# Attention with all matmuls in 64-row tiles, transposes by DMA, and weight quantisation in two integer passes

### What is the reference?

```python
xn = _layernorm(x, axis=-1)                       # x: (8, 2048, 1024)
x = x + attn(xn) + ffn(xn)
# attn: 16 heads of 64; q, k, v = xn @ w.T + b
scores = einsum('bthd,bshd->bhts', q, k) * scale
attn = softmax(scores)                            # keys with x[:, :, 0] == 0 masked
out = einsum('bhts,bshd->bthd', attn, v) @ wo_w.T + wo_b
# ffn: h = bit_linear(xn, w1); depthwise conv over 3 rows; silu; bit_linear(h, w2)
# bit_linear: rows of x rounded to 127 levels of their maximum,
#   weights to clip(round(w / mean|w|), -1, 1)
```

### Which lines change?

In the steady part of attention every contraction over 128 rows is split into two matmuls over 64 rows each, which accumulate in the same PSUM slot; scores were in 64-row tiles already. The halves of two jobs in the two banks are placed so that one job uses the upper rows while the other uses the lower ones. The product with V is split likewise, one half in each of two successive steps, and there are 7 instead of 5 buffers of exponentials. The placement of pieces is computed anew, with a limit of 925 ns of TensorE work a step. Projections of V for the later quarters take two key tiles in one job. The 16 quantised tiles of x are transposed by 128 DMAs on the Sync queue and no longer by TensorE and VectorE. Each weight chunk is quantised in two VectorE passes, through a 32-bit integer view of its buffer, where there were three. Evictions come ahead of the stream in a step.

```diff
-NP = 5
+NP = 7
...
+    half_ns = {"k": 216, "q": 216, "v": 109, "t": 118, "m": 60}
+    scores_ns, pv_ns = 216, 123
+            room = limit_ns[step] - scores_ns - pv_ns * len(pv_at[step]) + 8
...
+    def place_evenly():
+        limit_ns = [925] * NSTEP
+        while True:
+            pieces, misses = place_jobs(limit_ns)
+            if not misses:
+                return pieces
+            i = max(i for i in range(HS, min(misses) + 1) if limit_ns[i] == 925)
+            limit_ns[i] = 1115
...
+        def x_transpose(ti, c):
+            q.wait_ge(sem("xq_w"), ti + 1)
+            o = (ti % 2) * 1024 + c * 128
+            q.dma_start(out=xqTv[:, c, ti * 128:(ti + 1) * 128], in_=qbuf[:, o:o + 128],
+                        transpose=True).then_inc(sem("xq_t"), 16)
...
+            now = 2 if len(to_transpose) > 5 else 1
+            for ti, c in to_transpose[:now]:
+                x_transpose(ti, c)
...
+        def half_piece(job, half, p, last):
+            rows = slice(64 * half, 64 * half + 64)
+            if kind in "kqv":
+                mm = project(job, p, rows, first, last)
...
+        def pv_half(g, turn):
+            first = pv_turn[g] == turn
+            if first:
+                pv_ready(g)
+            for qt in range(4):
+                for hh in range(2):
+                    r = (hh + turn) % 2
+                    mm = pv_mm(g, hh, qt, slice(64 * r, 64 * r + 64),
+                               first and g % NT == 0 and qt == 0)
...
+            piece_phase(i, 0)
+            if pv_at[i]:
+                pv_group(i)
+            piece_phase(i, 1)
...
-            elif kind == "x":
-                v.tensor_copy(xqTv[:, 4 * b:4 * b + 4, a * 128:(a + 1) * 128],
-                              ps.rearrange("p (c t) -> p c t", c=4)).then_inc(sem("pq_ev"), 1)
...
-                    v.tensor_scalar(wt, wt, sc, 1.0, OP.mult, OP.min).then_inc(sem("wz"), 1)
-                elif part == 1:
-                    v.wait_ge(sem("wz"), 2 * n + 1)
-                    v.tensor_scalar(wt, wt, -1.0, meff[:, 0:1],
-                                    OP.max, OP.add).then_inc(sem("wz"), 1)
+                    v.tensor_scalar(wt.bitcast(I32), wt, sc, 1.0,
+                                    OP.mult, OP.min).then_inc(sem("wz"), 1)
...
-                    v.tensor_scalar(z8[:, (n % 4) * 1024:(n % 4 + 1) * 1024], wt,
-                                    meffneg[:, 0:1], None, OP.add, saturate=False).then_inc(
-                                        sem("wqv"), 1)
+                    v.tensor_scalar(z8[:, (n % 4) * 1024:(n % 4 + 1) * 1024], wt.bitcast(I32),
+                                    -1.0, None, OP.max, saturate=False).then_inc(sem("wqv"), 1)
...
+        t.wait_ge(sem("xq_t"), 128 * NT)
         mm1(0, 0)
```

More of the change, by code:

```diff
@@ L157, in _build @@
         jobs += head_after[i]
[L159 to L175, removed]
+    strm_items, n_x = [], 0
+    for kind, tiles in (("w", 12), ("z", 4)):
+        for ch in range(NW):
+            strm_items.append((kind, ch))
+            if (ch + 4) * tiles // NW > (ch + 3) * tiles // NW:
+                strm_items.append(("x", n_x))
+                n_x += 1
+        if kind == "w":
+            strm_items += [("m", 0), ("gap", 0)]
@@ new lines, in _build @@
+    assert n_x == NT
+    part_us = {"w": [1.2], "x": [0.8, 1.2, 0.4, 1.6], "m": [0.3], "gap": [10.0],
+               "z": [0.7, 0.7]}
+    evac_us = {"k": 0.65, "q": 0.65, "v": 0.85, "t": 0.65, "m": 1.0}
+    norm_us, step_us = 1.1, 0.92
+    n_half = {"k": 8, "q": 8, "v": 16, "t": 1, "m": 1}
+    half_ns = {"k": 216, "q": 216, "v": 109, "t": 118, "m": 60}
+    scores_ns, pv_ns = 216, 123
+    EVAC_HALF_STEPS = 4
+    FULL = NSTEP - 4
+    pv_turn = {}
+    pv_at = {i: [] for i in range(HS, NSTEP + 1)}
@@ new lines, in _build @@
+    for g in range(HS - 1, NSTEP):
+        if g >= FULL:
+            pv_at[g + 1].append((g, None))
+            continue
+        first = g + 1
+        if g >= NT and g % NT < 4:
+            first = g - g % NT + 4
+        pv_turn[g] = first % 2
+        for i in (first, first + 1):
+            pv_at[i].append((g, i % 2))
+    pv_groups, pv_done, pv_before, piece_turn = HS - 1, {g: g + 1 for g in range(HS - 1)}, {}, {}
+    for i in range(HS, NSTEP + 1):
+        pv_before[i], piece_turn[i] = pv_groups, pv_groups % 2
+        pv_at[i].sort(key=lambda e: e[0])
+        pv_groups += 1 if pv_at[i] else 0
+        for g, turn in pv_at[i]:
+            pv_done[g] = pv_groups
@@ L176, in _build @@
+    earliest, latest = {}, {}
     for it in range(NIT):
         hp, s0 = it // NQB, it * NT
-        big = [("v", (2 * it + m) % NT, 1 + (2 * it + m) // NT) for m in range(2)
-               if 2 * it + m < 3 * NT]
         if hp < NHP - 1:
[L181 to L185, removed]
-        if it >= 1:
-            due[("t", it - 1, 0)] = s0 + 5
@@ L189, in place_jobs @@
[L189 to L193, removed]
-        for step in range(HS, NSTEP):
[L195 to L222, removed]
@@ new lines, in _build @@
+            job = ("k", hp + 1, it % NQB)
+            earliest[job] = max(HS + 1, s0 - (it % NQB) * NT + 1)
+            latest[job] = (hp + 1) * 64 + 4 * (it % NQB) - 4
+        if it >= 2:
+            job = ("q", it, 0)
+            earliest[job] = max(HS + 1, s0 - 3 * NT + 1)
+            latest[job] = s0 - 4
+        if it >= 1:
+            earliest[("t", it - 1, 0)] = s0 + 5
+            latest[("t", it - 1, 0)] = s0 + 14
+    for quarter in range(1, 4):
+        for pair in range(NT // 2):
+            job = ("v", pair, quarter)
+            earliest[job], latest[job] = HS + 1, quarter * 128 + 2 * pair - 2
@@ new lines, in place_jobs @@
+    def place_jobs(limit_ns):
+        pieces = {i: ([], []) for i in range(NSTEP)}
+        wait_list = sorted(earliest, key=lambda jb: latest[jb])
+        free_at, cur, left, misses = [2 * HS + 4] * 2, [None, None], [None, None], []
+        for step in range(HS, NSTEP):
+            room = limit_ns[step] - scores_ns - pv_ns * len(pv_at[step]) + 8
+            for b in range(2):
+                ready = [jb for jb in wait_list if earliest[jb] <= step]
+                if cur[b] is None and free_at[b] <= 2 * step + 1 and ready:
+                    cur[b] = ready[0]
+                    left[b] = [n_half[cur[b][0]]] * 2
+                    bank[cur[b]] = b
+                    wait_list.remove(cur[b])
+            used = [[0, 0], [0, 0]]
+            lanes = ([], [])
+            for b in sorted((b for b in range(2) if cur[b]), key=lambda b: latest[cur[b]]):
+                job = cur[b]
+                cost, total = half_ns[job[0]], n_half[job[0]]
+                while True:
+                    options = []
+                    for phase in range(2 if pv_at[step] else 1):
+                        half = (piece_turn[step] + b + phase) % 2
+                        if left[b][half] and 2 * step + phase >= free_at[b]:
+                            length = max(used[phase][b] + cost, used[phase][1 - b])
+                            length += max(used[1 - phase])
+                            if length <= room:
+                                options.append((length, -left[b][half], phase, half))
+                    if not options:
+                        break
+                    _, _, phase, half = min(options)
+                    lanes[phase].append((used[phase][b], half, job, total - left[b][half]))
+                    used[phase][b] += cost
+                    left[b][half] -= 1
+                if not any(left[b]):
+                    if step > latest[job]:
+                        misses.append(latest[job])
+                    phase = 1 if any(e[2] == job for e in lanes[1]) else 0
+                    n = max(n for n, e in enumerate(lanes[phase]) if e[2] == job)
+                    lanes[phase][n] += ("last",)
+                    cur[b], free_at[b] = None, 2 * step + phase + EVAC_HALF_STEPS
+            for phase in range(2):
+                pieces[step][phase].extend((e[2], e[1], e[3], len(e) == 5)
+                                           for e in sorted(lanes[phase], key=lambda e: e[:2]))
+        misses += [latest[jb] for jb in wait_list]
+        return pieces, misses
@@ L225, in _build, with ends @@
+    def place_evenly():
+        limit_ns = [925] * NSTEP
+        while True:
+            pieces, misses = place_jobs(limit_ns)
[3 more added lines that the diff above has]
+            limit_ns[i] = 1115
     bank = {j: n % 2 for n, j in enumerate(jobs)}
-    step_pieces = place_jobs()
+    step_pieces = place_evenly()
+    def ends(step):
+        return [e[0] for phase in step_pieces[step] for e in phase if e[3]]
@@ L227, in _build @@
     room = []
     for i in range(NSTEP):
-        used = sum(evac_us[j[0]] for j, p in step_pieces[i] if p == last_piece[j[0]])
+        used = sum(evac_us[j[0]] for j in ends(i))
         used += norm_us if i % NT == 1 and i >= NT else 0
-        room.append(1.1 - used)
```

(150 more changed lines are left out.)

90 lines of the change are left out of this document (33 added, 57 removed).

### What did one profiled run look like?

One profiled execution on the slowest core, in us unless ns is written; L12 is line 12 of the kernel. 1 busy time (PEld: TensorE's weight loads), 2 busy tenths in 40 slices (PEclk: granted clock), 3 DMA queues, 4 the chain that ended last, 5 costly groups with the idle time before them and its releaser, 6 DMA issues.

```text
span 1125.6 us, 28290 instructions; the slowest of 8 cores (1120.3 to 1125.6 us)
## 1 busy us (share of the span) xinstructions
PE 1059.7 (94%) x9138; PEld 555.4 (49%) x9138; DVE 847.7 (75%) x1311; ACT 815.0 (72%) x1142; POOL 239.6 (21%) x262
## 2 busy tenths in 40 slices
PE   2799999999999999999879999899999999999998
PEld 1455565555565555555544444444444444444443
DVE  5648888898848888888616878777777777778766
ACT  3789999899999999999995666466666665557100
POOL 3400000000000000000120222343424332432684
PEclk9999999999999999999999999999999999999999
DMA  8777668676626868666662554484444544453362
GB/s 221 204 130 183 179 185 210 181 201 186 185 50 177 197 171 199 194 189 201 150 152 85 158 181 146 147 241 114 149 142 149 152 149 150 144 152 110 111 188 93
DMA packets 84059, 183.05 MB, mean 163 GB/s; under 512 B 24816, under 2 KB 28944, under 8 KB 83920
## 3 DMA queue, kind: packets, MB, share of 16 engines
q1 hardware_dynamic: 79248, 172.52, 52.4%
q0 software_dynamic: 4240, 8.69, 5.7%
q10 hardware_dynamic: 432, 0.04, 0.0%
HBM read 164.44 MB, written 25.17 MB: 168 GB/s over the span
## 4 chain that ended last, share of the span: by engine, by line
PE 78%; ACT 8%; DVE 6%; issue 5%; DMA 2%; POOL 1%; SPq 0%; DVEq 0%; ACTq 0%; POOLq 0%
PE psC L930 17%; PE psA L948 16%; PE psS L514 11%; PE psV L531 8%; ACT probs L417 6%; PE psQ L470 5%; PE psQ L461 5%; PE psQ L477 5%; PE psA L916 5%; PE psC L948 2%; DMA xhead<-x 1%; DVE amw L1095 1%; PE psQ L489 1%; PE psQ L483 1%; PE psS L445 1%
## 5 line engine op out<-in xcount | busy, mean ns | idle before, releaser
L417 ACT ACTIVATE probs<-psS 128x1024 bf16<-128x1024 f32 x512 | 497.5, 1031 | 34.3 <-PE psS L514 21.4
L930 PE MATMUL psC<-xqT,w1q_sb 128*128 128x512 bf16 x1024 | 241.0, 379 | 0.0
L948 PE MATMUL psA<-w2q_sb,hq 128*128 128x512 fp8e4 x896 | 212.6, 379 | 8.2 <-DVE hq L1121 8.1
L834 POOL TENSOR_TENSOR h_act<-h_act,shb_sb 128x512 f32<-128x512 f32 x128 | 165.6, 1298 | 228.2 <-DVE hq L1121 197.6
L531 PEld LDWEIGHTS psV<-v_sb,probs 128*128 128x128 bf16 x4096 | 179.7, 97 | 63.8 <-issue 18.2
L514 PE MATMUL psS<-qT,kroll 64*128 64x512 bf16 x1024 | 199.6, 385 | 10.9 <-ACT probs L417 9.7
L531 PE MATMUL psV<-v_sb,probs 128*128 128x65 bf16 x4096 | 200.6, 194 | 1.4 <-ACT probs L417 0.7
L930 PEld LDWEIGHTS psC<-xqT,w1q_sb 128*128 128x128 fp8e4 x1024 | 98.6, 98 | 114.8
L1079 DVE SCALAR_TENSOR_TENSOR u_sb<-psC,cws,u_sb 128x511 f32<-128x511 f32 x128 | 95.8, 749 | 76.9 <-ACT u_sb L859 56.5
L948 PEld LDWEIGHTS psA<-w2q_sb,hq 128*128 128x128 bf16 x896 | 86.9, 98 | 116.0 <-issue 13.5
L853 ACT ACTIVATE u_sb<-psC,edge,cws 128x1 f32<-128x1 f32 x96 | 33.8, 352 | 126.9 <-PE psC L930 126.9
(11 more groups left out here) (105 smaller groups left out, 994.3 us busy)
## 6 DMA issues: line engine op xcount, KB each, us to landing
strm<-w_t SPq DMA_DIRECT2D x128, 512.0 KB, 5.3
w2q_sb<-w2q_stage SPq DMA_DIRECT2D x112, 256.0 KB, 2.7
w1q_sb<-w1q_stage SPq DMA_DIRECT2D x64, 256.0 KB, 3.1
xhead<-x SPq DMA_DIRECT2D x16, 512.0 KB, 7.7
strm<-x SPq DMA_DIRECT2D x16, 512.0 KB, 5.2
xarea<-x SPq DMA_DIRECT2D x16, 512.0 KB, 5.8
res_stage<-xarea SPq DMA_DIRECT2D x16, 512.0 KB, 3.4
xarea<-res_stage SPq DMA_DIRECT2D x16, 512.0 KB, 6.0
```

The costliest lines, as they stand in the source:

```text
L417: s.activation(out=probs[:, (i % NP) * 1024:(i % NP + 1) * 1024], in_=psS[:, b * 1024:(b + 1) * 1024], func=AF.Exp, scale=0.125, bias=-B0) ...
L834: g.tensor_tensor(h_unit(r), h_unit(r), shb_unit(r), OP.mult).then_inc(sem("f_qa"), 1)
L930: mm = t.matmul(mbank(g), w1q_sb[:, o + cc * 256:o + cc * 256 + 128], xqTv[:, cc, tb * 512:tb * 512 + 512], start=(cc == 0), stop=(cc == N ...
L948: return t.matmul(gbank(k, j), hq[:, o:o + 128], w2q_sb[:, w:w + 512], start=(jc == 0), stop=(jc == NJC - 1))
```

### How long did it take before?

| | before |
|---|---|
| median of 3 runs | 1125.65 us (1125.26 to 1128.76) |
| profiled execution, its own time | 1127.57 us |
| its span, slowest core | 1125.6 us (cores 1120.3 to 1125.6) |
| TensorE (PE) busy | 1059.7 us, 94% |
| VectorE (DVE) busy | 847.7 us, 75% |
| ScalarE (ACT) busy | 815.0 us, 72% |
| granted TensorE clock, mean | 0.997 on core 2 |
| chain that ended last | PE 78%, ACT 8%, DVE 6%, issue 5% |

### What did the forecast say?

Attention was taken to bound the stretch where the change acts: 0.77 us of TensorE work a step under ScalarE's 0.926 saves 53 us, less some 11 us, so 42 us gained. Predicted 1084 us, between 1070 and 1116.

### Faster or slower?

The kernel now needs 8.2% more time.

The changed kernel takes 1222.11 us (median of 4 runs, 1216.46 to 1232.7) beside 1126.88 us of the kernel before: a ratio of 1.082, with a 95% interval of 1.080 to 1.085. It is 95 us slower, where 42 us less was forecast. Runs in which one die was granted a lower clock, as in the one of 1232.7 us, are left out of every ratio here.

What follows compares the result with a forecast made beforehand.

Steps and rivals of the forecast that it cites:

- 42 us less: Attention: 53 us from steps at ScalarE's pace, less some 11 us for crowded steps, norm and buffer waits.
- The step that failed: Attention: TensorE's step estimated at 0.22 + 0.25 + 0.3 for projections, 0.77 us in all, under ScalarE's 0.926.
- the second step: Attention: steps then follow ScalarE, 503 x 0.926 = 466 us instead of 519, 53 us less.
- The transposes and passes: VectorE loses 70 us of passes and evictions, off the path; 128 DMA transposes on the load queue should hide.
- strongest way: Attention: half-height context matmuls issued no faster, product 0.5 us, transposes delay weights; steps 1.04 us, kernel 1130 us.
- The 0.08 that it gave to slower: Whole kernel: chance 0.08 of slower, beside 0.87 for faster and 0.05 for the same.
- a change of tile mode: Attention steps: the change of row mode costs about 0.2 us a step; with all in 64-row tiles it goes.

Runs made afterwards that it cites:

- loads of 16 rows: Changed kernel with the stream's loads of weights and x after the first four cut to their first 16 rows: 1155.23 us.
- loads of one row: Changed kernel with the stream's loads after the first four cut to one row and one plain copy a tile for the transposes: 1147.11 us.

### Why was the prediction wrong?

**The cause of the loss.** Attention in 64-row tiles needs half as many TensorE instructions again (30,941 records instead of 20,627), in bursts: the product of one key tile with V is 16 matmuls and 16 weight loads where it was 8 and 8, and after each normalisation four or five tiles come at once, 72 weight loads within 1.7 us. TensorE's instructions come by DMA in blocks of 256. In the changed kernel the fetch that follows the end of a block starts 3.2 us later (median), takes 1.1 us, and TensorE resumes about 1.4 us after it: 5.7 us where everything is median, and 7.1 us in the median of the cases where TensorE had to stop. A block lasts 6.5 us on average and 4.1 at the least; before it was 9.5 and 7.8. So TensorE stood dry at 43 of 95 block ends, for 72 us, where the kernel before had no such gap. Behind the long gaps the clock was granted at half (1.2 GHz), for 82 us of attention where it had been none. That this is the cause, and not a companion, is shown in three ways. Each of the 43 gaps ends 1.2 to 1.6 us after a block of instructions has landed. With the stream's loads cut to an eighth and TensorE's program untouched the kernel went from 1222 to 1155 us (one run), while the same cut left the old kernel at 1126.6 (one run). And with only the product put back to 128 rows, so that a third of the blocks went, the gaps fell to 11 us, no more than ordinary places give, and the time to 1177 us.

The Trainium skill, "Runtime: NRT & Kernel Launch", section "Instruction fetch mechanics", says that instructions are fetched in blocks of 256 by a DMA queue of the engine's own, one block while the other runs. The trace agrees: 121 blocks for 30,941 records, and the one fetch between one block's end and the next brings the block that is needed at the next. The page adds that the fetch is hidden, since an engine dispatches more slowly than blocks arrive. Here the trace differs, with 43 dry ends of 95, and the measurement decides.

**The step that failed.** The prediction summed TensorE's step as 0.22 + 0.25 + 0.3 = 0.77 us of array time (scores, product, projections), found that below the 0.926 us of an exponential, and let the steps follow ScalarE. The sum had no term for instructions. 48 TensorE records a step at 0.93 us use up a block of 256 in 5 us, less than the 5.7 us that the next block takes to come, and the steps took 1.221 us. The numbers were in reach: the trace of the kernel before has 80 blocks on the instruction queue, a fetch there starts 3.9 us after a block's end and takes 1.0 us, and the change doubles the 4,096 matmuls of the product. The array time itself was right where it could be seen: in a stretch without a dry end sixteen half-height products take some 0.23 us from first to last start, and 15 exponentials ran in 14.03 us. But the second step, that all steps would then follow ScalarE at about 0.95 us, failed too, as the part on the overrated gain shows.

**The way the time splits.** Counting what each interval between exponentials has above 0.925 us: in the changed kernel intervals that touch a dry end hold 75 us, others at half clock 28 us, and all others 45 us; the kernel before has 51 us in all. 75 + 28 + 45 - 51 = 97 us, the loss. How much of the 28 us would have come without the dry ends wasn't isolated; 16 of the 19 stretches at half clock begin within or just behind one. Another begins behind a gap of a different kind, 2.8 us in which the first projection after a normalisation waited for VectorE to evict an earlier one; there are two such gaps over 2 us in attention, and the kernel before has none over 1.2 us.

**The gain that was overrated.** Even the undisturbed steps, with neither a dry end nor half clock, took 1.042 us on average, not 0.95, and so no less than the 1.027 us of the kernel before: the median is 0.97, but 36 of the 386 take 1.3 to 1.96 us. Most of these are tied to the program and not to the DMA traffic: 23 of the 36 take over 1.3 us with loads of 16 rows too, and 23 with loads of one row. With hardly any stream traffic the kernel still took 1147 us, 31 us more than the old tiles with DMA transposes and two passes. By the same count of intervals, its attention has 12 us more at dry ends, 11 us more in other intervals at half clock, and 10 us more in undisturbed steps. Without the first two it would be at 1147 - 12 - 11 = 1124 us, an estimate, beside the 1126.9 us of the kernel before: the forecast 42 us were not there to gain. One reason is the placement: a half that has no partner in the other rows takes a whole piece's time, and by the placement's own prices the halves fill 184 us of TensorE's time where full pieces would fill 146. With the product in 128 rows and the projections in halves this shows most: undisturbed steps took 1.11 us, against 1.005 in the old tiles with the transposes and passes. What the lone halves cost in the changed kernel is worked out and not isolated by a run.

**What was right.** The transposes and passes are a gain, as the prediction had it: in the old kernel, without the tiles, 128 DMA transposes and two integer passes brought 1% (1115.7 us, ratio 0.9895, 0.9865 to 0.9924). They hide off the path, and VectorE has less to do. In the changed kernel the transposes weren't free: plain copies in their place took it from 1222 to 1211 us.

**The way to the other side.** The prediction's strongest way was that half-height products are issued no faster one by one, 0.5 us a step, for 1130 us. The direction came, by another mechanism and far beyond that price: they are issued as fast as hoped, until the block ends. The 0.08 that it gave to slower was for a cause that the trace doesn't show. The Trainium skill, "TensorEngine Tiling (Array Packing)", section "Key Properties", says that a change of tile mode drains the array; the trace agrees (0.23 us idle ahead of the first 128-row weight load in the kernel before, none in the new one's step at 663 us). Removing it was worth less than what was paid for it.

### What carries over to other kernels?

Count instructions as well as array time: compare the time in which a kernel uses up 256 instructions of one engine with the 5 to 6 us that the next block took to come here under DMA load. A change that splits matmuls into more and shorter ones can be free on the array and still run dry. The sign here was a gap without a releaser inside a group, at every 256th record of the engine, which ended just behind a packet of its instruction queue. A stretch of TensorE idleness costs twice, since the clock may be granted at half behind it. And a gain read from the best stretches is an upper bound: set the mean of the undisturbed steps beside it before the forecast.

### What did the runs show of the hardware?

- TensorE had the running block of 256 instructions and the next one, no more: in attention the fetch of a block started only after the end of the block before the running one, and where it landed late TensorE stood still. From a block's end to the start of the fetch took 3.2 us (median) at a DMA share of 0.59 and 2.2 us at 0.15; the fetch took 1.1 us, and TensorE went on 1.2 to 1.6 us after it. That is about 5.7 and 4.7 us. At the 43 dry ends the whole took 4.5 to 10.6 us.
- The clock was granted at half for 3.4 or 6.8 us at a time, in 16 of 19 cases within or just behind a dry end with a gap of 1.5 to 4.1 us: at 187.0 us, 2 us into a gap, for 6.8 us.
- A VectorE pass from 32-bit integers to 8-bit floats over 128x1024 took 0.691 us, and one from floats to integers 0.748 us, against 0.748 to 0.751 us for the three float passes of the kernel before. 128 DMA transposes of 128x128 beside 144 loads of 512 KB on one queue cost the old tiles nothing that was measured: they were faster with them, and with the integer passes, than with TensorE's transposes. In the changed kernel plain copies in their place gave 11 us.
